# The third attention rebuilt: scores made twice, biases added on the matrix engine, the values' band by Toeplitz products

## The edit

Heads are now handled in pairs, 64 pairs of four steps. Scores are made once as queries by keys, only to find the maximum of each query, and a second time turned, keys by queries, with the negated maximum as two more rows of the product; the exponential of the turned scores goes straight to `PTS`. The relative bias, still taken through memory, is added in PSUM by TensorE with fp32 products: identity times `BIAS`, and `BIAS` times identity for the turned scores. The band of the probabilities no longer goes through memory: 16 products for each pair take it with pieces of the Toeplitz table `Z` (128 by 2048), VectorE masks the result, and `band_sum` sums it in a last product. `Z` is loaded ahead of the projection. The loop over sequences is written out.

```diff
+    c["skew_base"] = np.where(kk <= q, 0.0, NEG).astype(np.float32)
 
...
+    lane = np.arange(P)[:, None]
+    c["band_mask"] = (lane // HD == 15 - np.arange(16)[None, :]).astype(np.float32)
+    c["band_sum"] = (lane % HD == np.arange(32)[None, :]).astype(np.float32)
...
-def relative_heads(nc, stage, ident, qd3, kd3, out_d, vall, skew_d, band_d, rel_k, rel_v, tiles):
...
+                VR, BIAS, base, KS = blank
+                dve.memset(KS[:, 0, :].bitcast(F32), TWO_ONES).then_inc(blanked, 1)
+                dve.memset(KS[:, 1, :].bitcast(F32), TWO_ONES)
...
+                if blank is not None and i < SLOTS_R * 2:
+                    n = TB * i
+                    dve.tensor_copy(BIAS[:].rearrange("p k h c -> p (k h) c")[:, n:n + TB, :],
+                                    bass.AP(base[:].tensor, base[:].offset, [list(base[:].ap[0]), [0, TB], [1, 2 * P]]))
...
+SLOTS_R = 6
+SLOTS_D = 4
+LEAD_R = 9
+AHEAD = 8
+PAIRS = 8 * B
+STEPS_R = TB * PAIRS
+
+
+def relative_heads(nc, stage, ident, ident_bf, qd3, kd3, out_d, vall, skew_d, rel_k, tiles, spare):
+
+    MAKE = -LEAD_R - AHEAD
+    MINUS = -4
+    BAND, ATTEND_AT = 5, 8
+    END_R = TB * (PAIRS - 1) + 16
+    with Scope(nc, stage) as s:
+        QS, KS, VR, BIAS, Z, band_mask, band_sum = tiles
+        PTS = s.sb("PTS", [P, 2, 4, (3 * TB + 1) * P])
...
+        VB = spare[:, 0:4 * S].rearrange("p (h f) -> p h f", h=4)
+        RS = spare[:, 4 * S:8 * S].rearrange("p (a h c) -> p a h c", a=2, c=P)
+        st_ps, s_ps, o_ps = s.ps("st_ps", [P, 3, S]), s.ps("s_ps", [P, 2, 2, S]), s.ps("o_ps", [P, S])
...
+        ring, n = {}, 0
+        for t in range(MAKE, END_R):
+            k = pair_of(t, MAKE)
+            if k is not None:
+                ring["r", k] = n
+                n += 1
+            if 0 <= t + LEAD_R < STEPS_R:
+                ring["s", t + LEAD_R] = n
+                n += 1
+            for kind, k in (("m", pair_of(t, MINUS)), ("b", pair_of(t, BAND))):
+                if k is not None:
+                    ring[kind, k] = n
+                    n += 1
+        users = {r: key for key, r in ring.items()}
+
+        def freed(kind, k):
+            return {"r": rel_copied, "s": max_ready, "m": mt_copied, "b": band_copied}[kind], k + 1
+
+        def probs(T, h, kb, q0, n):
+
+            c0 = 3 * kb * P + q0
+            return PTS[:, T % 2, h, c0:c0 + n]
+
...
+                k = pair_of(t, MAKE + 1)
+                if k is not None:
+                    sp.wait_ge(rel_copied, k + 1)
+                    if k >= SLOTS_D:
+                        sp.wait_ge(bias_loaded[(k - SLOTS_D) % SLOTS_R], 16 * len(BIAS_WINDOWS) * ((k - SLOTS_D) // SLOTS_R + 1))
+                    sp.dma_start(diagonal(k % SLOTS_D), RS[:, k % 2]).then_inc(rel_stored[k % SLOTS_D], 16)
+                k = pair_of(t, MAKE + 4)
+                if k is not None:
+                    sp.wait_ge(rel_stored[k % SLOTS_D], 16 * (k // SLOTS_D + 1))
+                    if k >= SLOTS_R:
+                        sp.wait_ge(st_ready, 2 * TB * (k - SLOTS_R + 1))
+                    for r0, n, c0, m in BIAS_WINDOWS:
+                        sp.dma_start(BIAS[r0:r0 + n, k % SLOTS_R, :, c0:c0 + m], window(k % SLOTS_D, r0, n, c0, m)
+                                     ).then_inc(bias_loaded[k % SLOTS_R], 16)
+                k = pair_of(t, MINUS)
+                if k is not None:
+                    sp.wait_ge(mt_copied, k + 1)
+                    for par in range(2):
+                        sp.dma_start(cols(QS, KR6 + MROWS, (k // 8) % 2, par, k % 8, 0, S)[KR6:KR6 + MROWS], MT[2 * par:2 * par + 2, k % 2, :]
+                                     ).then_inc(mt_loaded[k % 2], 16)
...
+        @block.tensor
+        def _(pe):
+            def slot(kind, k):
+
+                r = ring[kind, k]
+                if r >= 2:
+                    pe.wait_ge(*freed(*users[r - 2]))
+                return s_ps[:, r % 2, :, :]
+
+            def relative(k):
+                b, g = k // 8, k % 8
+                pe.wait_ge(loaded[b % 2], 16 * 4 * (b // 2 + 1))
+                out = slot("r", k)
+                for j in range(TB):
+                    for par in range(2):
+                        last = pe.matmul(out[:, par, j * P:(j + 1) * P], cols(QS, KR6, b % 2, par, g, j * P, P), rel_k[64 * par:64 * par + KR6, :],
+                                         start=True, stop=True, skip_group_check=True)
+                last.then_inc(rel_ready, 1)
+
+            def scores(a):
+                k, j = a // TB, a % TB
+                b, g = k // 8, k % 8
+                w, ww = (j + 1) * P, min((j + 1) * P, 2 * P)
+                out = slot("s", a)
+                if j == 0:
+                    pe.wait_ge(bias_loaded[k % SLOTS_R], 16 * len(BIAS_WINDOWS) * (k // SLOTS_R + 1))
+                for par in range(2):
+                    pe.matmul(out[:, par, 0:w], cols(QS, KR6, b % 2, par, g, j * P, P), cols(KS, KR6, b % 2, par, g, 0, w),
+                              start=True, stop=False, skip_group_check=True)
+                for par in range(2):
+                    last = pe.matmul(out[:, par, w - ww:w], ident[:], BIAS[:, k % SLOTS_R, TB * par + j, 2 * P - ww:2 * P],
+                                     start=False, stop=True, skip_group_check=True)
+                last.then_inc(scores_ready, 1)
+
+            def turned_scores(t):
+                k, kb = t // TB, t % TB
+                b, g = k // 8, k % 8
+                if kb == 0:
+                    pe.wait_ge(mt_loaded[k % 2], 16 * 2 * (k // 2 + 1))
+                q0 = kb * P
+                for par in range(2):
+                    e = 2 * t + par
+                    if e >= 3:
+                        pe.wait_ge(probs_ready, e - 2)
+                    pe.matmul(st_ps[:, e % 3, q0:S], cols(KS, KR6 + MROWS, b % 2, par, g, q0, P), cols(QS, KR6 + MROWS, b % 2, par, g, q0, S - q0),
+                              start=True, stop=False, skip_group_check=True)
+                for par in range(2):
+                    e = 2 * t + par
+                    last = pe.matmul(st_ps[:, e % 3, q0:q0 + P], BIAS[:, k % SLOTS_R, TB * par + kb, P:2 * P], ident[:],
+                                     start=False, stop=True, skip_group_check=True)
+                    if kb + 1 < TB:
+                        last = pe.matmul(st_ps[:, e % 3, q0 + P:q0 + 2 * P], BIAS[:, k % SLOTS_R, TB * par + kb + 1, 0:P], ident[:],
+                                         start=False, stop=True, skip_group_check=True)
+                    last.then_inc(st_ready, 1)
+
+            def band(k):
+                T, p = k // 2, k % 2
+                pe.wait_ge(probs_ready, 2 * TB * (k + 1))
+                out = slot("b", k)
+                row = list(PTS[:].ap[0])
+                for g in range(8):
+                    for i in range(2):
+                        first = probs(T, 2 * p, 0, i * P + 16 * g, 16)
+                        moving = bass.AP(first.tensor, first.offset, [row, [(3 * TB + 1) * P, 2], [4 * P, TB - i], [1, 16]])
+                        o = out[:, g // 4, g % 4 * P + 16 * i:g % 4 * P + 16 * i + 16]
+                        to = bass.AP(o.tensor, o.offset, [list(o.ap[0]), [16 * TB, 2], [16, TB - i], [1, 16]])
+                        y = (240 if i == 0 else 112) - 16 * g
+                        last = pe.matmul(to, Z[:, y * HD:(y + 16) * HD], moving, start=(i == 0), stop=True, skip_group_check=True)
+                last.then_inc(band_ready, 1)
+
+            def attend(T, kb):
+                if kb == 0:
+                    pe.wait_ge(probs_ready, 16 * (T + 1) - 2 * (TB - 1))
+                    pe.wait_ge(vr_ready, T + 1)
+                    if T >= 1:
+                        pe.wait_ge(o_copied, T)
+                else:
+                    pe.wait_ge(probs_ready, 16 * (T + 1) - 2 * (TB - 1 - kb))
+                for h in range(4):
+                    pe.matmul(o_ps[32 * h:32 * h + 32, kb * P:S], VR[:, T % 2, h, kb, :], probs(T, h, kb, kb * P, S - kb * P),
+                              start=(kb == 0), stop=False, skip_group_check=True)
+
+            def attend_band(T):
+                pe.wait_ge(band_copied, 2 * T + 2)
+                for h in range(4):
+                    last = pe.matmul(o_ps[32 * h:32 * h + 32, :], band_sum[:], VB[:, h, :], start=False, stop=True, skip_group_check=True)
+                last.then_inc(pv_done, 1)
+
+            for t in range(MAKE, END_R):
+                k = pair_of(t, MAKE)
+                if k is not None:
+                    relative(k)
+                if 0 <= t + LEAD_R < STEPS_R:
+                    scores(t + LEAD_R)
+                if 0 <= t < STEPS_R:
+                    turned_scores(t)
+                T = quad_of(t, ATTEND_AT + 4)
+                if T is not None:
+                    attend_band(T)
+                k = pair_of(t, MINUS)
+                if k is not None:
+                    out = slot("m", k)[:, 0, :]
```

(118 more changed lines are left out.)

371 lines of the change are left out of this document (68 added, 303 removed).

## What the kernel has to compute

```python
def _L2_attn_ref(x, Wq, Wk, Wv, Wo, pek, pev):      # x: 8 x 512 x 128, H = 16, HD = 8, MAX_LEN = 128
    Q, K, V = (proj(Wq), proj(Wk), proj(Wv))         # b h s d
    scores = einsum('bhqd,bhkd->bhqk', Q, K) / SCALE
    idx = clip(k - q, -128, 128) + 128
    scores = scores + einsum('bhqd,qkd->bhqk', Q, pek[idx]) / SCALE
    scores = where(causal, scores, -inf)
    attn = softmax(scores, axis=-1)
    out = einsum('bhqk,bhkd->bhqd', attn, V)
    out = out + einsum('bhqk,qkd->bhqd', attn, pev[idx])
    return out.transpose(0, 2, 1, 3).reshape(b, s, D) @ Wo.T
```

## Baseline

| | us |
|---|---|
| time, median of 3 | 3976.09 (3969.28 to 3977.62) |
| span of the profiled execution | 4007.7 |
| PE busy over the span | 2909.6 (73%) |
| DVE busy | 2329.8 (58%) |
| ACT busy | 1745.9 (44%) |

### One profiled run, no edit

How to read it: one execution, slowest core, us unless ns; L and a number is a source line. 1 busy time by engine, 2 the same in 40 slices (tenths; PEclk the granted TensorE clock), 3 DMA queues, 4 the chain that set the end, 5 groups by cost and what they waited for, 6 DMA issues and landing times. The chain is left out here.

```text
span 4007.7 us, 66475 instructions
## 1 busy us (share of the span) xinstructions
PE 2909.6 (73%) x21547; PEld 1575.6 (39%) x21547; DVE 2329.8 (58%) x4741; ACT 1745.9 (44%) x4233; POOL 855.0 (21%) x1116
## 2 busy tenths in 40 slices
PE   3888765876668787777775777777778434958886
PEld 1444344544434444444442333333333224912221
DVE  5776485548656666666645444544545431377785
ACT  2556423212245455555543444444454211246666
POOL 4000012222244444444422000000000042032220
PEclk8899787878789998998986666666666656978889
DMA  6223120001000000000006777777777443243331
GB/s 185 46 55 65 27 75 1 1 11 36 1 19 19 20 10 19 11 19 19 10 10 180 192 191 187 191 193 185 196 190 196 106 135 109 62 59 58 57 63 30
DMA packets 458804, 324.68 MB, mean 81 GB/s; under 512 B 65714, under 2 KB 430700, under 8 KB 458484
## 3 DMA queue, kind: packets, MB, share of 16 engines
q1 hardware_dynamic: 431060, 288.12, 29.6%
q0 software_dynamic: 8928, 21.01, 1.8%
q10 hardware_dynamic: 18496, 11.66, 1.0%
HBM read 158.13 MB, written 147.07 MB: 76 GB/s over the span
## 5 line engine op out<-in xcount | busy, mean ns | idle before, releaser
L1207 DVE TENSOR_REDUCE a_soft_NM<-a_soft_s_ps 128x2 f32<-128x1024 f32 (+3 forms) x512 | 512.7, 1019 | 190.7 <-PE a_soft_s_ps L1133 100.1
L1253 ACT ACTIVATE a_soft_PTS<-a_soft_st_ps 128x512 f32<-128x512 f32 (+3 forms) x1024 | 459.2, 522 | 165.2 <-PE a_soft_st_ps L1109 100.4
L687 ACT ACTIVATE a_PR<-a_soft_s_ps,a_soft_least 128x128 f32<-128x128 f32 (+3 forms) x512 | 263.7, 526 | 342.8 <-DVE a_soft_least L662 246.6
L539 PE MATMUL a_soft_pt_ps<-net_ident,a_PR 128*128 128x128 f32 x1280 | 327.9, 368 | 117.0 <-ACT a_soft_PTS L641 110.6
L1104 PE MATMUL a_soft_st_ps<-a_soft_QS,a_soft_KS 50*128 50x512 bf16 (+4 forms) x1024 | 264.1, 373 | 51.4 <-ACT a_soft_PTS L1253 25.1
L539 PEld LDWEIGHTS a_soft_pt_ps<-net_ident,a_PR 128*128 128x128 f32 x1280 | 182.2, 179 | 215.0 <-ACT a_PR L687 155.0
L1146 PE MATMUL a_soft_o_ps<-a_soft_PTS,a_soft_VR 128*32 128x512 f32 (+3 forms) x2048 | 256.1, 575 | 0.1
L2415 PE MATMUL f_run_ps<-f_WQKV,f_run_HT 128*128 128x512 f32 x384 | 228.2, 685 | 18.8 <-POOL f_run_HT L2539 10.6
L2739 ACT ACTIVATE f_run_PB<-f_run_ps,f_run_MX 128x128 f32<-128x128 f32 x512 | 179.8, 377 | 133.6 <-DVE f_run_MX L2623 133.6
L2546 POOL TENSOR_TENSOR f_run_QK<-f_run_QK,w_RAW 128x512 f32<-128x512 f32 x128 | 163.2, 1275 | 347.6 <-DVE w_RAW L2601 345.3
L662 DVE CUSTOM_DVE_ANT_0 a_soft_s_ps<-a_soft_s_ps,a_BIAS 128x128 f32<-128x128 f32 (+1 forms) x256 | 92.8, 363 | 205.0 <-PE a_soft_s_ps L584 170.9
(11 more groups left out here) (409 smaller groups left out, 6357.8 us busy)
## 6 DMA issues: line engine op xcount, KB each, us to landing
a_BIAS<-skew_d SPq DMA_DIRECT2D x256, 191.0 KB, 4.3
band_d<-a_PR SPq DMA_DIRECT2D x256, 191.0 KB, 3.7
skew_d<-a_soft_RS SPq DMA_DIRECT2D x128, 256.0 KB, 4.4
a_soft_PB<-band_d SPq DMA_DIRECT2D x128, 256.0 KB, 3.1
query_rows_d<-a_proj_PARTS SPq DMA_DIRECT2D x96, 128.0 KB
key_rows_d<-a_proj_PARTS SPq DMA_DIRECT2D x96, 128.0 KB
a_soft_QS<-query_rows_d SPq DMA_DIRECT2D x32, 384.0 KB
f_run_V<-f_run_V SPq DMA_DIRECT2D x16, 512.0 KB, 4.5
```

Source lines behind the costliest of these rows:

```text
L539: last = pe.transpose(pt_ps[:, slot, kb * P:(kb + 1) * P], PR[:, n % NPR, OFF + kb * P:OFF + (kb + 1) * P], ident[:])
L687: act.activation(PR[:, n % NPR, OFF:OFF + width(j)], s_ps[:, n % 4, 0:width(j)], ACT.Exp, bias=least[:, n:n + 1], scale=-1.0).then_inc(pro ...
L1207: dve.tensor_reduce(NM[:, T % 2, j, p, :], s_ps[:, ring["s", a] % 2, :, 0:width(j)], AX.X, ALU.max, negate=True).then_inc(max_ready, 1)
L1253: act.activation(PTS[:, T % 2, 2 * p + par, kb, q0:S], st_ps[:, e % 3, q0:S], ACT.Exp, scale=scale).then_inc(probs_ready, 1)
```

## On the chip

The kernel now needs 1.5% more time.

The changed kernel takes 4034.15 us (4031.57 to 4034.94, 4 runs) against 3976.86 us before, 57 us more; the ratio is 1.0152, 95% interval 1.0138 to 1.0165. The forecast of slower holds, but the time lies under the range of 4070 to 4300 us: 205 us were forecast, a little more than a quarter of them came. The kernel before was timed again with each later group of runs and took 3966 to 3977 us, so differences between runs of different groups are good to about 10 us.

A forecast was written before the change was run, and what follows sets the result against it. TensorE was taken to bound the third attention: 17.7 us a pair (3.5 kept, 2.0 scores and maxima, 12.2 fp32 products) against 14.9, +180 us over 64 pairs, plus an estimated 25, so 3976 + 205, about 4180 us, range 4070 to 4300.

The forecast's parts named there:

- all that TensorE gave up: Third attention, removed for each pair of heads: 28 fp32 turns, 7.2 us, and waits for copies and the band from memory.
- The estimated 25 us for lead-in, drain and set-up: Around the third attention: longer pipeline lead-in and drain, plus loading the wider Toeplitz table, add an estimated 25 us.
- the price list: TensorE's time for a pair in the changed attention: 3.5 + 2.0 + 12.2 = 17.7 us, 3 us more than before.
- The 24 of 128 columns: Added fp32 products of 128 columns for each pair in the attention, at 304 ns each, 7.2 us.
- the eight of 96 columns: Added fp32 products of 96 columns for the band, for each pair in the attention, 2.0 us.
- the six of 256 columns: Added fp32 products of 256 columns for the biases, for each pair in the attention, an estimated 3.0 us.
- The rest of the pair: TensorE work in a pair besides new fp32 products: 3.5 us that stays, 2.0 us added score products and turned maxima.
- Eight more score products: Added bf16 score products for each pair in the attention, about 200 ns each; with the turned maxima 2.0 us together.
- The products that stayed: TensorE work of a pair that the change keeps: 4.3 us, or about 3.5 at the higher clock, 0.86 against 0.69.
- The 304 ns: Price of one packed fp32 product, read in the first layer as 14.6 us over 48, used for 128-column products.
- the 4.3 us of what stays: TensorE time left of a pair's busy 11.5 us in the attention after removing 28 turns at 7.2 us.
- The rival with a price on the other side: Attention: identity products cost no more than turns, about 170 ns, waits vanish; 12.5 us a pair, near 3870 us; faster 0.12.

## Afterwards

### Why the prediction was right in its side and wrong in its size

**The main cause of the measured outcome.** TensorE bounds the third attention after the change, and the change gives it more work than it takes away. In the trace after, TensorE is busy 200 of every 200 us in the body of the attention, at the full clock (1.00), and a pair of heads takes 15.5 us against 14.9 to 15.0 before; 11.3 us of the 15.5 are the new fp32 products (first biases 3.84, turned biases 3.82, Toeplitz pieces 3.64). Two runs show that these are the time: without the 16 Toeplitz products the kernel took 3804 us instead of 4034, 230 us less where their price times 64 is 233; with the biases of the first scores on VectorE instead of TensorE it took 3843 us, 191 us less, and was 3.2% faster than the kernel before (ratio 0.9682, 0.9664 to 0.9701). One part of the change, eight identity products a pair that VectorE could have spared, is thus more than the whole loss of 57 us.

**What of the forecast held.** That the added products would outweigh all that TensorE gave up, that all waits would vanish from the body of the attention, that VectorE, ScalarE and the halved traffic would stay hidden, and that fp32 products are two instructions where a turn is one: all are in the trace (VectorE 63 and ScalarE 65 busy us in 200, DMA 97 instead of 189 GB/s). That TensorE also bounded the stretch before held only in part: eight more score products for each pair of the kernel before, expected at 2.2 us if TensorE were the bound, cost 51 us or 0.8 us a pair, and the rest ran in waits. The pace of before, 14.9 us a pair, gives 954 us for 64 pairs, and the stretch before is 970 us long. The estimated 25 us for lead-in, drain and set-up had no rows behind them; they came as 12.6 us ahead of the attention and 12 to 18 us in it, with an 18.9 us wait for the first bias, and that they come near is luck.

**The step that failed** is the price list, "17.7 us for each pair", with 15.5 measured; 2.2 us in each of 64 pairs are 141 us, nearly the whole gap of 146 us to the forecast 4180. Two kinds of terms were too large.

- The fp32 products: 12.2 us forecast, 11.3 measured. The 24 of 128 columns were priced at 304 ns, in all 7.3 us (the forecast writes 7.2), and took 6.3, 262 ns each; the eight of 96 columns were put at 2.0 and took 1.8; the six of 256 columns were put at 3.0 and took 3.2.
- The Toeplitz products were priced by their columns. With half the columns moved the kernel took 4033 us, no less. Each takes two instructions of 114 ns, and the loads of their fresh 128 by 128 fp32 pieces run beside them without a gap, so the loads are the likeliest bound; no run made them smaller. The Trainium skill (TensorE: Matmul & The Clock Gate, section LDWEIGHTS (loading the stationary operand)) puts a load at the number of its columns over 1.2, which is 107 ns here; the trace agrees within 7 ns.
- The rest of the pair: 5.5 us forecast, 4.2 measured. Eight more score products were priced at 200 ns each, again as busy time over count, and cost 0.96 us in all and not 1.6. Here two heads stand on different partitions (0 and 64), and both products of 256 columns are passed in 0.21 us together; in the kernel before one alone took 0.21 us (from 2602.14 to 2602.35 us). The products that stayed take 3.0 us and not 3.5: the scores among them are paired now as well, and the clock is 1.00 where 0.86 had been assumed.

The 304 ns were a misreading of the trace before, and not the price at a lower clock. They are the busy time of products in the first layer's feed-forward network divided by their number (14.6 us over 48). Where most of these ran the granted clock was already 1.00, and six instructions, three products, passed from start to start in 0.68 us, 0.23 us a product:

```profile
534.00:539.00 5.00, 4.78 (x39) 4.57 (x40) 4.53 (x7) 1.59 (x3) 0.16 (x1) 1.00 0.30 101
...
534.93 0.83 PE L1501 MATMUL f_run_y_ps<-f_run_WD,f_run_HQT 128*128 128x128 f32 x6
535.61 0.39 PE L1499 MATMUL f_run_y_ps<-net_X,net_ident 128*128 128x128 f32 x2
```

A row of the trace overlaps the next one: instructions that start 0.11 us apart are each 0.275 us long, and the last of a group counts in its full length. The priced row has groups of four, 0.61 us of busy time where the steps make 0.45. The same overlap makes 28 turns 7.2 us where their steps come to 6.1, so the 4.3 us of what stays were too few (5.6 by steps), which hid a part of the error.

**Why the clock went so high.** The forecast raised the clock from 0.69 to 0.86 for want of idle time alone, and it stood at 1.00. The runs show two things at work. Waits do lower it: the changed kernel, made to wait about 3.2 us once a pair, had 0.90 and took 4360 us, of whose extra 5.1 us a pair 1.9 are dearer products. But the larger part goes with the turns. The kernel before with its 28 turns a pair made as real products, twice the instructions and every wait kept, went from 0.67 to between 0.86 and 0.90 and lost 57 us only (ratio 1.0137); with its score products doubled, TensorE as busy (85%) but the turns left as they were, the clock stayed at 0.65. By the Trainium skill (TensorE: Matmul & The Clock Gate, Part 4: PE-mode transpose) the turning mode does not count as busy in the same way for the clock gate; these two runs agree, though they do not tell the mode from the doubled number of instructions. Turns could still run at the upper of the two levels (2.4 GHz), when the clock stood there: in the kernel before four of them passed in 0.59 us at a clock of 1.00, 147 ns each, and in 1.05 us at 0.50, the lower level (1.2 GHz), 262 ns each:

```profile
2602.35 0.66 PE L539 MATMUL a_soft_pt_ps<-net_ident,a_PR 128*128 128x128 f32 x4
2602.94 0.33 PE L584 MATMUL a_soft_s_ps<-a_KS,a_QS 48*128 48x384 bf16 x1
...
2617.59 1.11 PE L539 MATMUL a_soft_pt_ps<-net_ident,a_PR 128*128 128x128 f32 x4
2618.64 1.94 PE L560 MATMUL a_soft_o_ps<-a_soft_PTS,a_VR 128*32 128x512 f32 x8
```

So a good part of what turns cost in the kernel before was the price of a low clock that went with the turns themselves, and the change, which takes them all away and the waits too, moved everything left to the full clock.

**The rival with a price on the other side**, products with the identity as cheap as turns, 12.5 us a pair and 3870 us, did not come: such a product takes two instructions and 0.23 to 0.33 us with up to 128 columns, against about 0.15 us for a turn at the full clock. Its own figures do not follow from the rows either: 258 ns at 0.69 would be 207 ns at 0.86 and not 170, and 12.5 us a pair would give about 3847 us with the 25 us of set-up. What remains open: how the 7.4 us ahead of the projection divide; part of them may be GpSimd's longer list of small stores for the tables, which ends about 5 us later, but no run took it out.

### What to carry to other kernels

Before moving an add from VectorE to TensorE, look which of the two is bound: here VectorE stood idle two thirds of the time while eight fp32 identity products a pair cost 191 us. Read prices as steps between starts in a dense stretch and not as busy time over count, which came out at 304 ns for a product whose step was 0.23 us; look at the clock of the stretch from which a price is taken. An fp32 product with a fresh 128 by 128 stationary piece took about 0.23 us here, with 48 columns as with 128. A stretch made of turns ran at a lower clock than its busy share suggested; here, turns exchanged for the same number of real products (twice the instructions) raised the clock of all that stands between them, though the kernel as a whole still took 57 us more.

### What the runs showed of the hardware that was not expected

- Of two stretches in which TensorE was busy 85 and 86%, one with turns had a clock of 0.65, the other with the same turns as real fp32 products 0.86.
- An fp32 instruction with a fresh 128 x 128 piece passed in 113 to 114 ns with 48, 64, 96 or 128 columns; with 256 columns (identity as the stationary piece) it took 267 ns.
- Eight bf16 products of 48 rows by 128 columns, for two heads on different partitions, passed in 0.23 us, 29 ns each; a pair of 256 columns on different partitions passed in 0.21 us, as did a single one in the kernel before.
- Behind one wait of 3.25 us TensorE's products ran at half rate for about 4 us, behind another of 2.99 us they did not.
